# A fused attention and mixture-of-experts block: steps in a new order, idle-time products on TensorE, and one bias product a chunk

**Profile.** How to read it: one execution, slowest core, us unless ns; L and a number is a source line. 1 busy time by engine, 2 the same in 40 slices (tenths; PEclk the granted TensorE clock), 3 DMA queues, 4 the chain that set the end, 5 groups by cost and what they waited for, 6 DMA issues and landing times.

```text
span 402.8 us, 5894 instructions
## 1 busy us (share of the span) xinstructions
PE 293.1 (73%) x1879; PEld 238.1 (59%) x1879; DVE 223.5 (55%) x597; ACT 156.5 (39%) x256; POOL 153.2 (38%) x163
## 2 busy tenths in 40 slices
PE   0597182403500299898899989999899998999995
PEld 0496041202200166655689978989799895785784
DVE  3956993032100475887756884635884774263275
ACT  1253242103200477986752312432334325543540
POOL 3330277777775000000006664746555667000000
PEclk9999997555565569999999999999999999999998
DMA  8799011111111000430037677666677683423152
GB/s 230 231 335 347 33 54 55 53 53 53 53 53 46 0 0 2 130 108 0 2 105 216 216 216 225 196 207 203 194 225 219 201 243 97 158 90 99 48 158 78
DMA packets 44781, 52.65 MB, mean 131 GB/s; under 512 B 5182, under 2 KB 30914, under 8 KB 44624
## 3 DMA queue, kind: packets, MB, share of 16 engines
q1 hardware_dynamic: 38096, 36.26, 30.6%
q0 software_dynamic: 4352, 8.47, 6.1%
q10 hardware_dynamic: 2304, 7.56, 5.3%
HBM read 34.82 MB, written 15.87 MB: 126 GB/s over the span
## 4 chain that ended last, share of the span: by engine, by line
PE 51%; another core or an unknown queue 19%; DVE 13%; ACT 9%; issue 5%; DMA 2%; DVEq 1%; SPq 0%; ACTq 0%
PE bank L1198 13%; PE bank L1148 7%; PE bank L1162 6%; PE bank L990 6%; PE bank L1211 6%; PE bank L1006 3%; DMA x_tok<-x 2%; ACT L500 2%; PE bank L1073 1%; DVE moe L899 1%; DVE work L641 1%; DVE stats L790 1%; PE bank L1177 1%; ACT padC L500 1%
## 5 line engine op out<-in xcount | busy, mean ns | idle before, releaser
L409 POOL DMA_INDIRECT y_tok<-moe x72 | 74.1, 1029 | 132.2 <-DVE moe L905 109.7
L1198 PE MATMUL bank<-moe 128*128 128x128 f32 x576 | 77.5, 277 | 3.8 <-DVE moe L899 2.4
L1198 PEld LDWEIGHTS bank<-moe 128*128 128x128 f32 x576 | 70.2, 192 | 7.8 <-DVE moe L899 4.3
L561 ACT ACTIVATE moe<-bank 128x512 f32<-128x512 f32 x36 | 21.5, 597 | 71.3 <-PE bank L1198 65.0
L402 POOL DMA_INDIRECT slot_x<-late,slot_i x32 | 31.2, 976 | 33.0 <-DVE slot_i L758 23.6
L899 DVE TENSOR_TENSOR moe<-moe,bank 128x512 f32<-128x512 f32 x36 | 24.7, 685 | 33.0 <-remote 13.8
L1211 PE MATMUL bank<-w3s,moe 128*128 x288 | 38.1, 275 | 0.1
L1211 PEld LDWEIGHTS bank<-w3s,moe 128*128 128x128 f32 x288 | 35.2, 192 | 1.3 <-issue 1.3
L402 POOL DMA_INDIRECT slot_x<-rows,slot_i x32 | 30.8, 961 | 9.7 <-issue 9.7
L1162 PE MATMUL bank<-wts,rows 128*128 128x128 f32 x256 | 32.4, 275 | 0.0
L1063 PE MATMUL bank<-padC,wts 128*128 128x512 f32 x16 | 10.5, 742 | 30.1 <-DVE padA L819 28.5
(11 more groups left out here) (156 smaller groups left out, 516.0 us busy)
## 6 DMA issues: line engine op xcount, KB each, us to landing
moe<-w SPq DMA_DIRECT2D x72, 256.0 KB
slot_x<-padC ACTq DMA_DIRECT2D x8, 585.0 KB, 3.6
moe<-slot_x SPq DMA_DIRECT2D x36, 130.0 KB
late<-y_tok SPq DMA_DIRECT2D x8, 512.0 KB, 4.3
x_tok<-x SPq DMA_DIRECT2D x8, 256.0 KB, 7.8
late<-rows SPq DMA_DIRECT2D x8, 256.0 KB, 3.9
out<-late SPq DMA_DIRECT2D x8, 256.0 KB, 2.6
y_tok<-moe POOLq DMA_INDIRECT x72
```

What stands on the lines that cost most here:

```text
L409: pool.indirect_dma_start(out=y_tok[:, :], out_offset=bass.IndirectOffsetOnAxis(xs[:, r % XB, u, C:C + 1].bitcast(I32), 0), in_=ys[:, r % ...
L561: nc.scalar.activation(s1[:, r % 2, :], H1_M[:, :], ACT.Silu).then_inc(S["m_s1"], 1)
L1198: mm = nc.tensor.matmul(into[:, (2 * a + u) * P:(2 * a + u + 1) * P], w12b[:, r % WB, u, at:at + P], xs_t[:, r % 2, u * P:(u + 1) * P], st ...
```

**Starting point.**

| what | value |
|---|---|
| time, median of 3 runs (lowest, highest) | 405.81 us (405.75, 406.33) |
| the profiled execution's own time | 404.59 us |
| its span in the profile | 402.8 us |
| busy: PE, PEld, DVE, ACT, POOL | 73%, 59%, 55%, 39%, 38% |
| chain that ended last | PE 51%, another core or an unknown queue 19%, DVE 13%, ACT 9%, issue 5% |

**Computes.**

```python
x = L0_attn_x                                    # (2, 2048, 128), float32: 4096 tokens
xn = _layernorm(x, axis=-1)
s = _L0_attn_ref(xn, ...)                        # linear attention, see below
g = _silu(_L0_ffn_ref(xn, Wg, W1, W2, W3))       # 8 experts, 2 for each token
x = x + s * g

def _L0_attn_ref(x, ...):
    x = x + _dwconv(x, cpe1_w, cpe1_b)           # 3 taps along the sequence
    xn = _ln(x, norm1_g, norm1_b)
    act_res = silu(xn @ actp_w + actp_b)
    xi = silu(_dwconv(xn @ in_w + in_b, dwc_w, dwc_b))
    qk = xi @ qk_w + qk_b
    q, k = elu(qk[..., :c]) + 1.0, elu(qk[..., c:]) + 1.0
    kv = einsum(rope(k), xi) / n                 # per head
    attn = einsum(rope(q), kv) * z + _dwconv(xi, lepe_w, lepe_b)
    x = x + attn * act_res @ out_w + out_b
    x = x + _dwconv(x, cpe2_w, cpe2_b)
    return x + gelu(_ln(x) @ fc1_w + fc1_b) @ fc2_w + fc2_b

def _L0_ffn_ref(x, Wg, W1, W2, W3):
    top_v, top_i = top_k(x @ Wg.T, 2)
    for e in range(8):                           # weighted by softmax(top_v)
        out += (silu(x @ W1[e].T) * (x @ W2[e].T)) @ W3[e].T * w_e
```

**Change tried.** All four parts of the list of steps are laid anew. Up to the routing, three steps move from before R to after it: the first convolution taps on VectorE (bV.0) and the first two transposes of stage b (bT.0, bT.1), besides bA.4 on ScalarE. A new helper runs products whose result nobody reads, 128 by 512 each: 10 before the first transpose of stage a and 1 before each later one, 7, 2 and 5 within the routing, and 3 before the first step back of stage b. The key bias, which was a product for each quarter of a chunk, becomes one product for the chunk.

```diff
-A_ORDER = ("aS.0 aS.1 aN.0 aT.0 aL.0 aN.1 aS.2 aN.2 aN.3 aT.1 aL.1 aS.3 aT.2 aT.3 aN.4 aL.2 aN.5 bA.0 aL.3 bA.1 aT.4 "
-           "aN.6 aN.7 aT.5 aL.4 K3 aT.6 aT.7 bA.2 aL.5 aL.6 bV.0 aL.7 bA.3 bA.4 bT.0 bT.1 R").split()
-BCD_ORDER = ("bA.5 bT.2 bS.0 bK.0 bA.6 bV.1 bN.0 bT.3 bK.1 bS.1 bP.0 cA.0 bV.2 bP.1 bT.4 cA.1 bK.2 bA.7 bT.5 bP.2 bN.1 "
...
+A_ORDER = ("aS.0 aS.1 aN.0 aN.1 aS.2 aT.0 aN.2 aN.3 aT.1 aT.2 aL.0 aS.3 aL.1 aT.3 aN.4 aL.2 aL.3 aN.5 aT.4 aT.5 aN.6 "
+           "aL.4 aN.7 aL.5 K3 aT.6 aT.7 aL.6 bA.0 bA.1 bA.2 aL.7 bA.3 R").split()
+BCD_ORDER = ("bT.0 bT.1 bV.0 bA.4 bT.2 bS.0 bK.0 bV.1 bT.3 bK.1 bA.5 bN.0 bP.0 bS.1 cA.0 bP.1 bA.6 bK.2 bA.7 cA.1 bV.2 "
...
+            def keep_busy(into, times):
+                for _ in range(times):
+                    nc.tensor.matmul(into[:, :], ident, kon[:, 0:CH], start=True, stop=True)
+
             def a_turn(c):
+                keep_busy(bank[7], 10 if c == 0 else 1)
                 pe.wait_ge(S["a_n"], c + 1)
...
             def route():
+                keep_busy(bank[2], 7)
                 pe.wait_ge(S["set_v1"], 4)
                 pe.wait_ge(S["r_mask"], 1)
...
                 mm.then_inc(S["r_totc"], 1)
+                keep_busy(bank[2], 2)
                 pe.wait_ge(S["r_totb"], 1)
...
                 mm.then_inc(S["r_rank"], 1)
+                keep_busy(bank[2], 5)
...
             def b_back(c):
+                if c == 0:
+                    keep_busy(K_B, 3)
                 pe.wait_ge(S["b_nm"], c + 1)
...
             def c_key(c):
...
+                nc.tensor.matmul(K_C[:, :], ones_b[0:3, :], kb3[:, :].unsqueeze(1).broadcast_to([3, TPC, C]), start=True, stop=False)
                 for i, t in enumerate(quarters(padded(padC, c))):
-                    nc.tensor.matmul(K_C[:, P * i:P * (i + 1)], t, w("k_w"), start=True, stop=False)
-                    mm = nc.tensor.matmul(K_C[:, P * i:P * (i + 1)], ones_b[0:3, :], kb3[:, :], start=False, stop=True)
+                    mm = nc.tensor.matmul(K_C[:, P * i:P * (i + 1)], t, w("k_w"), start=False, stop=(i == TPC - 1))
                 mm.then_inc(S["c_k"], 1)
```

More of the change, by code:

```diff
@@ L39 @@
 XB, YB, WB = 8, 4, 3
-A_ORDER = ("aS.0 aS.1 aN.0 aT.0 aL.0 aN.1 aS.2 aN.2 aN.3 aT.1 aL.1 aS.3 aT.2 aT.3 aN.4 aL.2 aN.5 bA.0 aL.3 bA.1 aT.4 "
-           "aN.6 aN.7 aT.5 aL.4 K3 aT.6 aT.7 bA.2 aL.5 aL.6 bV.0 aL.7 bA.3 bA.4 bT.0 bT.1 R").split()
-BCD_ORDER = ("bA.5 bT.2 bS.0 bK.0 bA.6 bV.1 bN.0 bT.3 bK.1 bS.1 bP.0 cA.0 bV.2 bP.1 bT.4 cA.1 bK.2 bA.7 bT.5 bP.2 bN.1 "
[4 rows of a table removed]
-             "cT.7 eA.0 dG.3 cKV.6 dT.2 cKV.7 cE.1 dO.2").split()
-MOE_ORDER = ("X.0 dN.3 H1.0 X.1 H2.0 dT.3 H1.1 dA.4 X.2 eA.1 H2.1 dG.4 dA.5 Y.0 H1.2 X.3 H2.2 Y.1 eV.0 H1.3 X.4 H2.3 "
[9 rows of a table removed]
[L59 to L63, removed]
+A_ORDER = ("aS.0 aS.1 aN.0 aN.1 aS.2 aT.0 aN.2 aN.3 aT.1 aT.2 aL.0 aS.3 aL.1 aT.3 aN.4 aL.2 aL.3 aN.5 aT.4 aT.5 aN.6 "
+           "aL.4 aN.7 aL.5 K3 aT.6 aT.7 aL.6 bA.0 bA.1 bA.2 aL.7 bA.3 R").split()
+BCD_ORDER = ("bT.0 bT.1 bV.0 bA.4 bT.2 bS.0 bK.0 bV.1 bT.3 bK.1 bA.5 bN.0 bP.0 bS.1 cA.0 bP.1 bA.6 bK.2 bA.7 cA.1 bV.2 "
[4 rows of a table added]
+             "eA.0 cQ.7 cK.6 eA.1 dO.2 cKV.5 eV.0 cT.6 cK.7 dA.4 dN.3 cT.7 dG.3 cKV.6 cKV.7 cE.1 dT.3 eT.0").split()
+MOE_ORDER = ("X.0 eS.0 dG.4 eT.1 dO.3 H1.0 X.1 H2.0 dN.4 H1.1 X.2 dG.5 H2.1 Y.0 H1.2 X.3 H2.2 Y.1 H1.3 X.4 eN.0 H2.3 "
[8 rows of a table added]
+             "Y.32 H1.34 X.35 H2.34 Y.33 eN.2 H1.35 eK.3 H2.35 Y.34 eT.6 eK.4 Y.35 eT.7 eK.5").split()
+MLP_ORDER = ("eF.0.0 eS.3 eF.0.1 eN.3 eF.0.2 eF.0.3 eF.1.0 eF.1.1 eF.1.2 eF.1.3 eK.6 fZ.0 eF.2.0 eF.2.1 eK.7 fZ.1 fO.0 "
+             "eF.2.2 eF.2.3 eO.0 eO.1 fO.1 eF.3.0 eF.3.1 fZ.2 fZ.3 eF.3.2 eF.3.3 eO.2 eF.4.0 eF.4.1 eF.4.2 eF.4.3 fO.2 "
+             "eF.5.0 eF.5.1 eO.3 eF.5.2 eF.5.3 eF.6.0 fO.3 eF.6.1 eO.4 eF.6.2 fZ.4 eF.6.3 fO.4 eF.7.0 fZ.5 eF.7.1 eO.5 "
+             "fZ.6 fO.5 eF.7.2 eF.7.3 eO.6 eO.7 fZ.7 fO.6 fO.7").split()
 ORDER = [step.split(".") for step in A_ORDER + BCD_ORDER + MOE_ORDER + MLP_ORDER]
```

**After the run.** The kernel now needs 0.68% more time.

The changed kernel took 408.23 us (median of 27 runs, 406.62 to 413.01), the kernel before 406.01 us beside it (27 runs). The ratio is 1.0068, with a 95% interval of 1.0047 to 1.0090: 0.7% slower, where 10 us less were forecast. The profiled execution of the changed kernel took 409.18 us, with a span of 407.4 us. The experiments ran on other chips, and on one of these the same pair stood at 0.9987 (0.9952 to 1.0022): there the change did nothing that can be measured. On neither of the two chips was there a gain of the size forecast. Ratios leave out executions more than 1.5% above the fastest of their kernel.

A forecast was written before the change was run, and what follows sets the result against it. TensorE at its lower level was taken to bound stage a, and the end of GpSimd's scatters to be the floor of stages b and c. The sum was 405.8 - 7 - 2 - 1 = 395.8 us, predicted as 396 us, range 387 to 405.

The forecast's parts named there:

- That TensorE was slow in the first stage, and that the products lift it: Stage a: TensorE is the bound at its lower level; products without effect bring the faster level before the first transpose.
- That the logits end 8 us earlier, less about 1 us of products on the way: Stage a: logits follow VectorE and end near 28 us instead of 35.85 us; counted as 7 us in the sum.
- That an earlier end of the scatters moves everything behind it by the same amount: Stages b and c: the end of the scatters is their floor; an earlier start moves it by the same 7 us.
- ScalarE's standstill of 28 us: Scatter window: ScalarE waits 28 us for something unseen and goes on at 135.2 us; taken as ending with the scatters.
- The way to the other side that the prediction named: Scatter window: standstills fall earlier, about 10 us of stages b and c is left afterwards, 408 us; chance of slower 0.11.
- That the single key bias gives 2 us: Key bias, 6.5 us for 28 products: one per chunk saves perhaps 3 us, 2 of them on the path.
- That the new order of the rest gains 1 us: Order after the key bias: could not be priced, experts and MLP near full TensorE use; 1 us of gain allowed.

**Why the prediction was wrong.**

The change was forecast to take 10 us off, and made the kernel 0.7% slower on the first chip and changed nothing that can be measured on another. The main cause is that the one gain it has, scatters that start 3.0 us earlier where 7 us were forecast, is gone by the first query (VectorE's first step on the queries, behind the scatters: 139.0 us instead of 137.8 us), and that the new order of the expert stage then adds about 4 us (134.9 us instead of 130.5 us) by holding TensorE up. These are figures of one trace of each kernel, and the two spans differ by 4.6 us where the medians differ by 2.2 us.

**That TensorE was slow in the first stage, and that the products lift it: right.** A product of the logits went from 205 to 109 ns. With the products left out, in the new order, the first scatter fell back by 3 to 4 us, to 48.0 us. In the old order the products did not bring it forward at all (48.8 us).

**That the logits end 8 us earlier, less about 1 us of products on the way: a mis-sized term.** The first ten end at 15.1 us, where the first transpose used to start at 13.2 us: 1.9 us. The one product ahead of each of the seven later turns takes 0.86 to 0.96 us on the chain, 6.3 us in all, since TensorE has no idle time there once it works without a pause from 15.1 to 31.9 us. Together that is 8.2 us. From the first transpose to the last logits it took 22.7 us before, and 10.4 us after without the products in between: 12.2 us less. Less the 8.2 us, the logits ended 4.0 us earlier, not 7. Two more products stood in the middle of the routing, from 38.0 to 39.8 us, and the routing from logits to slots grew from 10.7 to 11.7 us. What is left is the 3.0 us at the first scatter.

**That an earlier end of the scatters moves everything behind it by the same amount: the step that failed.** The scatters ended 2.6 us earlier, but the first query came 1.2 us later, and on another chip 2.3 us earlier and 1.5 us later. Between the last scatter and the first query lay 9.1 us before and 13.0 us after. ScalarE's standstill of 28 us, which the prediction took as it was and could not explain, is a wait for TensorE: from about 60 us on, while the scatters run, its results reach the others ever later. In the changed kernel ScalarE got one projection at 112.9 us, the next, two instructions on (a float32 product of 128 by 512 is two in the trace), at 118.5 us, and four transposes at 129.7 us, 2.8 us an instruction, while TensorE's record ends the last of these at 90.3 us. So, as far as the traces show, what counts is which products have gone through before that begins. In the kernel before, ScalarE answered TensorE's first step back (the transposes of the first normalized chunk) at 54.4 us and the second chunk's projection at 60.6 us. In the changed one the first convolution taps come behind the routing on VectorE, and three products stand ahead of the first step back, whose answer comes at 57.2 us; the second chunk's projection is answered at 70.2 us. The activation of the first two chunks of values, done at 97 us before, is left for 132.6 us. With the three products taken out the projections did come earlier, but the experts by only 0.8 us, so they alone are not it; the place of the first taps was not tested. The way to the other side that the prediction named, 408 us through work left behind the scatters, was the right one for the first half of the loss. That its 408 us agree with the measured 408.2 us is luck, since the expert stage, which it does not have, is the other half.

One rival for the cause of the standstill is an instruction fetch. The Trainium skill, page "Runtime: NRT & Kernel Launch", section "Instruction fetch mechanics", says that engines stream their instructions through a DMA queue of their own in blocks of 16 KiB. In the trace before, the instruction queues move nothing from 65 to 152 us, and the standstill ends at 135.2 us, so no fetch ended it. In the changed kernel they move nothing from 77 to 167 us, and it ends at 129.7 us.

**That the single key bias gives 2 us: not seen on the path.** From 138 to 200 us TensorE's time for the keys fell from 20.6 us (14.1 and 6.5) to 11.9 us (9.0 and 2.9), more than forecast, part of it through the clock. Yet from the first to the last query it took 52.0 us instead of 52.5 us: TensorE waits there for ScalarE and VectorE. The bias was not changed by itself in any run.

**That the new order of the rest gains 1 us: the wrong sign.** In the changed kernel's expert stage one wait of TensorE lasts 3.0 us, one 2.0 us and one 1.5 us; before, none on that chip was over 1.5 us (on the other chip the kernel before has two of 1.7 and 1.8 us). With the old order of the experts and the MLP put back, the kernel took 410.0 us against 412.3 us for the changed one on the same chip, and its expert stage 132.9 us against 138.4 us; single executions of the two overlap (410.0 to 414.9 us and 407.0 to 417.2 us), so the size of the gain is uncertain. Over eleven traces the stage took 134.9 to 138.8 us with the new order and 130.5 to 135.9 us with the old. The 3.0 us are tied to one step: an inverse square root of 1.7 us in GpSimd's queue, with two scatters right ahead of it and six behind it almost without a pause. TensorE's result then reaches ScalarE late by 3.6 us, and after the wait the granted clock is lower (0.60 in the mean from 268 to 272 us). With GpSimd's roots left out (VectorE copies the variance instead, and the last norm lacks its scale) that wait was gone; with them it stood at 3.0 to 3.6 us in each kernel with the new order of the experts. The 2.0 us follow in the same way from a late result, for which VectorE waits 1.5 us behind four scatters; this wait stays without the roots.

Open is why TensorE's results come late while GpSimd issues scatters back to back; nothing was run on that alone, and in the first stretch the scatters had run for about 13 to 16 us before it began. Open is also why the loss of 0.7% shows on one chip and not on the other. The traces show where: the stage behind the experts took 68.2 us instead of 67.4 us on the first chip, and 66.5 us instead of 71.1 us on the other.

**What to carry to other kernels.**

Work added to warm an engine belongs into its idle time alone: as soon as it has made that engine fast enough to be wanted without a pause, every further product of it is on the path. An earlier end of a long stage is a gain only if what has to follow it is no more than before: count what was finished at that end, not only when it came. And a new order can't be judged by how full the engines are; look for the waits behind the queue that both sides share, here GpSimd's.

**What the runs showed of the hardware that was not expected.**

While GpSimd issues indirect transfers back to back, one each 1.27 us, TensorE's results reach ScalarE and VectorE, from about 60 us on, at a pace of 2.1 to 2.8 us an instruction of the trace, up to 39 us after their recorded end (90.3 us against 129.7 us). A result of ScalarE reached its reader at once in the same stretch (ready at 113.5 us, read by VectorE at 113.6 us). In the expert stage the same shows in small, and in the kernel before too: there, behind six scatters without a pause, VectorE took at 281.2 us a product recorded as done at 278.1 us, 3.1 us late. Behind the eight scatters around the root it was 3.6 us in the changed kernel, and 3.6 to 5.1 us in each of the five traces with the new order and the roots. That the scatters are the cause fits all this, but no run took them away.

So the recorded end of a product is not when its reader may start. The Trainium skill, page "Perfetto Trace Analysis", section "Tensor Engine Instruction (MATMUL, LD_WEIGHTS)", says that the profile estimates this end from the size of the instruction. The trace here agrees: the four transposes recorded at 89.26 us for 1.06 us were read 39 us later by an engine that had stood idle for 10.5 us right before.

The granted clock of the kernel before reads 1.00 from 13 to 58 us, while eight transposes took 1.80 us at 25.6 us and 0.87 us at 216.2 us. Before the first change of clock that this trace records, the durations tell the level, and that column does not.
